# State-space steps: order of ScalarE's decays and VectorE's differences, and the bank of two second halves

### What does this kernel compute?

```python
proj = jnp.einsum('bsd,ed->bse', x, in_proj_w)
gate, hBC, dt = proj[..., :INTER], proj[..., INTER:INTER + CONV_DIM], proj[..., INTER + CONV_DIM:]
...
hBC = jax.nn.silu(jnp.transpose(xc, (0, 2, 1)))      # xc: causal conv of 4 taps, and its bias
...
L = jnp.exp(_segsum(A_dt))
Y_diag = jnp.einsum('bzlhn,bzshn,bhzls,bzshp->bzlhp', Cc, Bc, L, xch)
...
Y_off = jnp.einsum('bzlhn,bzhpn,bhzl->bzlhp', Cc, prev, jnp.exp(A_cum))
Y = (Y_diag + Y_off).reshape(b, s, H, P) + hs * D[None, None, :, None]
...
g = y * jax.nn.silu(gate)
gg = g.reshape(b, s, G, INTER // G)
var = jnp.mean(gg * gg, axis=-1, keepdims=True)
gg = gg * jax.lax.rsqrt(var + EPS)
out = gg.reshape(b, s, INTER) * norm_w
return jnp.einsum('bsi,oi->bso', out, out_proj_w)
```

### What was edited?

In a step that projects a pair, ScalarE's order was SiLU of the inputs, SiLU of both halves of the gate, Square of half 1 of pair n-1, decays; it becomes SiLU of the inputs, decays, SiLU of the gate's half 0, Square of half 1, SiLU of the gate's half 1. VectorE makes the second half of the differences ahead of the skip instead of at the step's end. The gate's second half, and C's, are multiplied into the bank `b_o`, which only the output projection used in the groups, in place of `b_first`, except for the pair that is projected in the tail; the SiLU and the taps of C's second half move into the tail. In the prologue two turned tiles swap banks, and VectorE's seven semaphores there become one that counts.

```diff
-    b_proj = ((b_first, b_second), (b_third, b_first))
...
-    ts_banks = (b_t, b_o, b_y, b_x, b_t)
...
+    ts_banks = (b_t, b_y, b_o, b_x, b_t)
...
-    def freed(u, z, h):
-
-
-        return (bank_free[(0, 1, 2, 0)[2 * z + h]], (u * 2 + 1, u + 1, u + 1, u * 2 + 2)[2 * z + h] + CREDIT)
+    def of_bc(r):
+        return isinstance(r, int) and r == 0
+
+    def in_tail(r):
+        return isinstance(r, int) and r == 1
+
+    def proj_bank(r, z, h):
+        return (b_first, b_second, b_third, b_first if in_tail(r) else b_o)[2 * z + h]
+
+    def freed(g, r, z, h):
+
+
+        half = 2 * z + h
+        if half == 3 and not in_tail(r):
+            return (bank_free[3], g * 8 + (1 if of_bc(r) else r) + CREDIT)
+        count = (g * 10 + (r + (1 if of_bc(r) or in_tail(r) else 2)), g * 9 + (r + 1), g * 9 + (r + 1), g * 10 + 3)[half]
+        return (bank_free[(0, 1, 2, 0)[half]], count + CREDIT)
 
...
-            def multiply(weights, z, u, h):
+            def multiply(weights, z, g, r, h):
                 w, at = weights[0], weights[1][z]
-                free, count = freed(u, z, h)
+                free, count = freed(g, r, z, h)
                 pe.wait_ge(free, count - 1)
                 cols = slice(h * HALF, (h + 1) * HALF)
                 passes = [ab for c_ in range(DC) for ab in split_passes(
                     w[:, at + c_, :], w[:, at + DC + c_, :], m.xh[:, c_, cols], m.xl[:, c_, cols])]
                 for i, (x, w_) in enumerate(passes):
-                    last = nc.tensor.matmul(b_proj[z][h][:, :], x, w_, start=i == 0, stop=i == len(passes) - 1)
+                    last = nc.tensor.matmul(proj_bank(r, z, h)[:, :], x, w_, start=i == 0, stop=i == len(passes) - 1)
                 last.then_inc(half_ready, 1)
...
                 if bc:
                     for h in range(2):
                         bc_silu(g + 1, 0, h)
-                    first_tap(u, 1, cv + 1, t0 + GROUPS, 0)
-                    first_tap(u, 1, cv + 1, t0 + GROUPS, 1)
+                    first_tap(*to, 1, cv + 1, t0 + GROUPS, 0)
+                    first_tap(*to, 1, cv + 1, t0 + GROUPS, 1)
                     square(g, j - 1, 1)
                     bc_silu(g + 1, 1, 0)
-                    bc_silu(g + 1, 1, 1)
                 else:
                     for h in range(2):
                         silu_pair(g, j + 1, 1 - k, h)
-                    for h in range(2):
-                        silu_gate(g, j + 1, 1 - k, h)
+                    decays(n + 1, 1 - k)
+                    silu_gate(g, j + 1, 1 - k, 0)
                     if not first:
                         square(g, j - 1, 1)
-                    decays(n + 1, 1 - k)
+                    silu_gate(g, j + 1, 1 - k, 1)
 
             def tail(g, more):
                 square(g, GP - 1, 0)
                 if more:
-                    for h in range(2):
-                        first_tap(g * 9 + 10, 0, g * 10 + 12, (g + 1) * GP, h)
+                    first_tap(g + 1, 1, 0, g * 10 + 12, (g + 1) * GP, 0)
                 square(g, GP - 1, 1)
                 if more:
+                    bc_silu(g + 1, 1, 1)
+                    first_tap(g + 1, 1, 0, g * 10 + 12, (g + 1) * GP, 1)
                     for h in range(2):
                         silu_pair(g + 1, 0, 0, h)
                     silu_gate(g + 1, 0, 0, 0)
@@ -1847,17 +1859,17 @@
 
         @block.vector
         def _(dve):
-            def add_taps(u, z, cv, t0, h):
+            def add_taps(g, r, z, cv, t0, h):
 
                 dve.wait_ge(acc_ready, cv * 2 + h + 1)
                 acc = conv[h][:, :].rearrange("p (b s) -> p b s", b=2)
-                src = b_proj[z][h][:, :].rearrange("p (b s) -> p b s", b=2)
+                src = proj_bank(r, z, h)[:, :].rearrange("p (b s) -> p b s", b=2)
...
                 if left:
                     if not bc:
                         differences(n + 1, 1 - k, 0)
-                    add_taps(u, 0, cv, t0, 0)
-                    add_taps(u, 0, cv, t0, 1)
+                    add_taps(*to, 0, cv, t0, 0)
+                    add_taps(*to, 0, cv, t0, 1)
+                    if not bc:
+                        differences(n + 1, 1 - k, 1)
                 skip(n, k, 0)
                 if bc:
-                    add_taps(u, 1, cv + 1, t0 + GROUPS, 0)
+                    add_taps(*to, 1, cv + 1, t0 + GROUPS, 0)
                 scale_off(n, k)
                 add_off(n, 0)
-                if bc:
-                    add_taps(u, 1, cv + 1, t0 + GROUPS, 1)
-                elif left:
-                    differences(n + 1, 1 - k, 1)
 
             def tail(g, more):
                 n = g * GP + GP - 1
                 skip(n, 1, 1)
                 add_off(n, 1)
                 if more:
-                    add_taps(g * 9 + 10, 0, g * 10 + 12, n + 1, 0)
-                    add_taps(g * 9 + 10, 0, g * 10 + 12, n + 1, 1)
+                    add_taps(g + 1, 0, 1, g * 10 + 11, g + (1 + PAIRS + GROUPS), 1)
+                    add_taps(g + 1, 1, 0, g * 10 + 12, n + 1, 0)
+                    add_taps(g + 1, 1, 0, g * 10 + 12, n + 1, 1)
                     mask_cb(g + 1, 0)
                     differences(n + 1, 0, 0)
```

More of the change, by code:

```diff
@@ L1332, in state_space @@
     half_ready = sem("half_ready")
-    bank_free = [sem(f"proj_bank_free{b}") for b in range(3)]
+    bank_free = [sem(f"proj_bank_free{b}") for b in range(4)]
     acc_ready, tap_done, act_done = sem("acc_ready"), sem("tap_done"), sem("act_done")
@@ L1371, in state_space @@
     neg_a = m.head[:, 2:3]
[L1372 to L1375, removed]
+    ts_abs, ts_exp, ts_relu, ts_log = (sem("ts_" + n) for n in ("abs", "exp", "relu", "log"))
+    ts_dve, ts_fixed, ts_sum = (sem("ts_" + n) for n in ("dve", "fixed", "sum"))
     ts_chunk0, ts_grow, ts_turned, ts_set = (
         sem("ts_" + n) for n in ("chunk0", "grow", "turned", "set"))
-    ts_banks = (b_t, b_o, b_y, b_x, b_t)
+    TS_ONE_PLUS, TS_LOST, TS_SOFT, TS_DT, TS_A_DT, TS_ACUM = 1, 3, 4, 5, 6, 6 + TT
+    ts_banks = (b_t, b_y, b_o, b_x, b_t)
     ts_proj = (b_y, b_x)
@@ L1462, in phase @@
                         load_growth(n + 2, j % 2)
-            sp.wait_ge(ts_acum, TT)
+            sp.wait_ge(ts_dve, TS_ACUM)
             sp.dma_start(acum_rows.rearrange("j e t -> (j e) t"), acum[:, :]).then_inc(stored, 16)
@@ L1557, in turn_steps @@
                     pe.wait_ge(ts_set, 1)
-                pe.wait_ge((ts_dt, ts_dt, ts_acum, ts_acum, ts_chunk0)[q], (1, 1, TT, TT, NB)[q])
+                pe.wait_ge((ts_dve, ts_dve, ts_dve, ts_dve, ts_chunk0)[q], (TS_DT, TS_DT, TS_ACUM, TS_ACUM, NB)[q])
                 src = (dt, dt, acum, acum, gated[:, 7, :])[q]
@@ L1568, in prologue @@
                     for h in range(2):
-                        multiply(weights, z, 0, h)
+                        multiply(weights, z, 0, 0, h)
                 weights = pair_weights(0, 0)
                 for h in range(2):
-                    multiply(weights, 0, 1, h)
-                multiply(weights, 1, 1, 0)
+                    multiply(weights, 0, 0, 1, h)
+                multiply(weights, 1, 0, 1, 0)
                 for q in range(4):
@@ L1578, in prologue @@
                 cb_products(0, 1)
-                multiply(weights, 1, 1, 1)
+                multiply(weights, 1, 0, 1, 1)
                 cb_products(0, 2)
             def step(g, j, k, first, left):
-                n, u = g * GP + j, g * 9 + j + 2
+                n, to = g * GP + j, (g + 1, 0) if is_last(g, j) else (g, j + 2)
                 turn_hs(g, j, k, 0, first)
@@ L1589, in step @@
                     w = bc_weights(g + 1) if is_last(g, j) else pair_weights(n + 1, 1 - k)
-                    multiply(w, 0, u, 0)
-                    multiply(w, 0, u, 1)
+                    multiply(w, 0, *to, 0)
+                    multiply(w, 0, *to, 1)
                 if first:
@@ L1595, in step @@
                 if left:
-                    multiply(w, 1, u, 0)
+                    multiply(w, 1, *to, 0)
                 if first:
@@ L1600, in step @@
                 if left:
-                    multiply(w, 1, u, 1)
+                    multiply(w, 1, *to, 1)
             def tail(g, more):
-                u, n = g * 9 + 10, g * GP + GP - 1
+                n = g * GP + GP - 1
                 outputs(n, 1, 1)
@@ L1607, in tail @@
                     w = pair_weights(n + 1, 0)
-                    multiply(w, 0, u, 0)
-                    multiply(w, 0, u, 1)
-                    multiply(w, 1, u, 0)
+                    multiply(w, 0, g + 1, 1, 0)
+                    multiply(w, 0, g + 1, 1, 1)
+                    multiply(w, 1, g + 1, 1, 0)
                     cb_products(g + 1, 0)
@@ L1620, in tail @@
                 if more:
-                    multiply(w, 1, u, 1)
+                    multiply(w, 1, g + 1, 1, 1)
                 pe.wait_ge(rstd_done, g + 1)
@@ L1676, in _, with first_tap, silu @@
         def _(act):
-            def first_tap(u, z, cv, t0, h):
```

(70 more changed lines are left out.)

### What did one profiled run look like?

One profiled execution on the slowest core, in us unless ns is written; L12 is line 12 of the kernel. 1 busy time (PEld: TensorE's weight loads), 2 busy tenths in 40 slices (PEclk: granted clock), 3 DMA queues, 4 the chain that ended last, 5 costly groups with the idle time before them and its releaser, 6 DMA issues.

```text
span 2680.5 us, 49745 instructions
## 1 busy us (share of the span) xinstructions
PE 2423.5 (90%) x14783; PEld 1224.1 (46%) x14783; DVE 1648.1 (61%) x2277; ACT 1423.2 (53%) x2074; POOL 1244.6 (46%) x1259
## 2 busy tenths in 40 slices
PE   5799999999999978798998998998998998989969
PEld 3244444444444424354555454454554554544544
DVE  4355655555566646566576576666665675765746
ACT  3355555555555541476376366375474563663742
POOL 2255455555555551066165274273362571661651
PEclk8799999999999988999999999999999999999989
DMA  4688888888888871154054153252251351450620
GB/s 107 196 218 236 234 237 233 238 242 232 235 232 234 239 213 46 50 136 126 20 138 108 32 136 90 61 132 73 67 144 47 88 136 35 117 125 20 134 60 32
DMA packets 398198, 367.31 MB, mean 137 GB/s; under 512 B 248930, under 2 KB 284338, under 8 KB 398146
## 3 DMA queue, kind: packets, MB, share of 16 engines
q1 hardware_dynamic: 365474, 252.87, 38.1%
q0 software_dynamic: 32672, 113.79, 13.2%
HBM read 178.86 MB, written 81.79 MB: 97 GB/s over the span
## 4 chain that ended last, share of the span: by engine, by line
PE 33%; issue 8%; POOL 6%; ACT 6%; DVE 4%; ACTq 1%; POOLq 1%; DVEq 0%
PE bank L1504 16%; PE bank L1642 10%; POOL g_t L2077 3%; ACT acum_slot L1708 2%; PE bank L1535 2%; POOL gated L2087 2%; DVE conv L1858 2%; PE bank L1524 2%; ACT y L1713 1%; ACT gated_h L1819 1%; ACT acum_slot L1705 1%; DVE gated L2047 1%; PE bank L1670 1%; DVE gated_l L2055 1%; PE bank L1626 1%
## 5 line engine op out<-in xcount | busy, mean ns | idle before, releaser
L1504 PE MATMUL bank<-xT_hi,w_pair 128*128 128x512 f16 x2048 | 654.1, 387 | 42.7 <-DVE conv L1858 42.7
L937 ACT ACTIVATE probs<-bank 128x512 f32<-128x512 f32 x512 | 304.9, 597 | 373.5 <-PE bank L856 368.6
L1858 DVE SCALAR_TENSOR_TENSOR conv<-bank,chan,conv 128x510 f32<-128x510 f32 (+2 forms) x480 | 352.1, 745 | 227.9 <-ACT conv L1682 201.1
L2077 POOL TENSOR_TENSOR g_t<-acum_slot,cb_diag 128x512 f32<-128x512 f32 x256 | 319.5, 1269 | 295.1 <-ACT acum_slot L1708 273.6
L1504 PE MATMUL bank<-xT_lo,w_pair 128*128 128x512 f16 x1024 | 395.9, 387 | 0.0
L989 DVE TENSOR_REDUCE neg_max<-bank 128x2 f32<-128x512 f32 x512 | 324.2, 685 | 115.9 <-PE bank L837 115.3
L1504 PEld LDWEIGHTS bank<-xT_hi,w_pair 128*128 128x128 f16 x2048 | 204.2, 100 | 292.7 <-issue 46.8
L1642 PE MATMUL bank<-wout,gated_h 128*128 128x512 f16 x1024 | 305.8, 380 | 18.4 <-DVE gated_l L2055 18.4
L2095 POOL TENSOR_TENSOR sq_sum<-sq_sum,y 128x512 f32<-128x512 f32 x128 | 163.2, 1275 | 196.1 <-ACT y L1713 195.9
L975 DVE SCALAR_TENSOR_TENSOR q_l<-bank,q_h 128x512 f16<-128x512 f32 x128 | 87.8, 686 | 196.6 <-ACT q_h L910 196.6
L837 PE MATMUL bank<-key_m,q_b 89*128 89x256 f16 x1024 | 169.7, 277 | 43.0 <-DMA q_a<-q_l 19.0
(11 more groups left out here) (214 smaller groups left out, 4218.8 us busy)
## 6 DMA issues: line engine op xcount, KB each, us to landing
acum_slot<-acum_rows SPq DMA_DIRECT2D x128, 512.0 KB, 4.1
pair_raw<-_L_attn_b_in_proj_w_dram POOLq DMA_DIRECT2D x64, 512.0 KB, 5.8
pair_cut<-w_pair POOLq DMA_DIRECT2D x64, 512.0 KB, 3.6
rope_raw<-in_L_attn_a_Wq_rope_dram SPq DMA_DIRECT2D x64, 256.0 KB, 5.4
out_raw<-L_attn_b_out_proj_w_dram POOLq DMA_DIRECT2D x64, 256.0 KB, 6.5
q_b<-q_h SPq DMA_DIRECT2D x128, 128.0 KB, 2.4
q_a<-q_h SPq DMA_DIRECT2D x128, 128.0 KB, 2.4
q_a<-q_l SPq DMA_DIRECT2D x128, 128.0 KB, 2.5
```

Source lines behind the costliest of these rows:

```text
L937: nc.scalar.activation(probs[u][:, :, :].rearrange("p e q -> p (e q)"), st_bank[u % 2][:, :], ACT.Exp, scale=EXP_SCALE).then_inc(exp_done, 1)
L1504: last = nc.tensor.matmul(b_proj[z][h][:, :], x, w_, start=i == 0, stop=i == len(passes) - 1)
L1858: nc.vector.scalar_tensor_tensor(acc[:, :, back:], src[:, :, 0:256 - back], chan[:, ds(t0, 1), 3 - back], acc[:, :, back:], ALU.mult, ALU. ...
L2077: nc.gpsimd.tensor_tensor(g_t[e][:, :], acum_k[k][:, e, h * HALF:(h + 1) * HALF], cb_diag[:, 4 * h:4 * h + 4, :].rearrange("p t l -> p (t ...
```

### How fast was the old version?

| what | before |
|---|---|
| median of 3 runs (lowest to highest) | 2684.2 us (2679.03 to 2690.38) |
| the profiled execution: its time, its span | 2682.07 us, 2680.5 us |
| TensorE matmul busy, share of the span | 2423.5 us, 90% |
| VectorE, ScalarE, GpSimd busy | 1648.1, 1423.2, 1244.6 us |
| granted TensorE clock, mean | 0.97 |
| one first tap (L1682), one tap of VectorE (L1858) | 766 ns, 745 ns |
| one `weigh` (L2077), one addition of squares (L2095) | 1269 ns, 1275 ns |

### What was predicted before the run?

TensorE was taken to bound the state-space steps, stopping in nearly every step for GpSimd's weighted matrices. 74 us lost to the new loop and 38 gained made 36 slower: 2720 us, range 2688 to 2748.

### Faster or slower?

New time over old: 1.0388, so slower.

The changed kernel takes 2789.36 us (median of 4 runs, 2783.45 to 2789.91), beside 2683.28 us before: a ratio of 1.0388, 95% interval 1.0361 to 1.0414, so 106 us slower. The profiled execution has a span of 2787.4 us and a mean granted clock of 0.953.

What follows compares the result with a forecast made beforehand.

Steps and rivals of the forecast that it cites:

- ScalarE's Square of half 1 behind the decays: Inner steps: the new order puts this Square behind the decays with GpSimd's order unchanged, closing a loop in every step.
- The banks: TensorE's bank wait of 42.7 us should go: about 32 gained in the tails; in the prologue perhaps 6 stay.
- The loop of one step: Inner steps: Square, GpSimd, taps, Exps and gate sum to 17.3 us, about 17.1 with overlaps; 9.3 lost per group, 74 over eight.
- VectorE's moved differences ... off this loop: Inner steps: VectorE's moved differences delay the skip by 1.2 us, which was claimed to lie off the loop.
- TensorE waits 2.6 us for the weighing from the third step on: Each group's inner steps: GpSimd's next weights stand behind the gating, so TensorE waits 2.6 us from the third step.
- The way to the other side: Inner steps: loop stays under TensorE's 14.5 us, some 85 us of waits go, kernel 2599; faster by over 0.5%: chance 0.12.

### Why was the prediction wrong in size and right in direction?

The forecast was 2720 us (range 2688 to 2748), slower by 36; measured were 2789.4, slower by 106. The main cause was the one forecast: **ScalarE's Square of half 1 behind the decays**. GpSimd adds that Square up ahead of gating the next half and weighing the next decays, and ScalarE's next Square and first tap, and VectorE's next skip, wait for GpSimd; so each inner step became one loop over three engines. With that one line put ahead of the decays, and all else as changed, the kernel took 2601.8 us, 188 less.

Point by point:

- **The banks: right, 38 us forecast, 45 measured.** With the new banks alone and both orders put back the kernel took 2639.8 us beside 2685.3. A group of eight steps with its tail fell by 5.9 us, where the wait in a tail of the kernel before had been 4.6. (The forecast's own terms, 32 us in the tails and 4.7 in the prologue, make 37.)
- **The loop of one step: right in kind, 17.1 to 17.3 us forecast, 18.95 measured.** This is the step that failed: the loop was summed with every instruction at its length in the trace of before, and without VectorE's differences. In the changed kernel these took 2.28 us in place of 1.21, for GpSimd weighed at that time, and at this length they stand on the loop. When the weighing was replaced by a write that reads nothing, all differences took 1.21 us again, the period was 17.5 us and the kernel took 2716.8 us, 73 less, against a miss of 69. 58 of the 73 are the shorter period of the inner steps; of the other 15 a part may come from the write, which takes 0.52 us where the weighing takes 1.27. That this run came within 4 us of the forecast is in part luck: its loop cost 77 us where 74 were forecast, and the banks gave 45 where 38 were.
- **Why they meet.** One event, the end of the addition of squares, releases both: VectorE makes the skip and adds the off-diagonal part, 1.3 us, and starts the differences; GpSimd gates, 1.2 us, and starts weighing. In the changed kernel's trace they start 0.25 us apart, at 2188.16 and 2187.91. Each order alone does a part of this. With ScalarE's new order and VectorE's old one the half ahead of the taps took 2.28 us in the inner steps and the other 1.22; with VectorE's new order and ScalarE's old one the moved half took 1.5 and the other 1.21, and the mean weighing 1.45 where it was 1.27. With both, either half takes 2.3.
- **The contention costs time only on the loop.** With the Square put ahead of the decays the differences still took 1.87 us in the mean, and that kernel is the fastest of all, at 2601.8 us.
- **"VectorE's moved differences ... off this loop": wrong at the length that they took.** The loop was drawn through gating, Square of half 0 and first tap. The skip of half 1 waits for the same addition, and behind it stand the first half of the differences, which was not moved, and then the taps. At 1.21 us both ways end nearly together (the first tap at 2189.48, the differences at 2188.16 + 1.21 = 2189.37); at 2.28 the way through VectorE ends last, and the taps start at 2190.36. The moved half, at 2.31 us, delays the second Relu by 0.65 us. At 1.21 us no Relu waited for it in an inner step.
- **VectorE's move helps here.** With ScalarE's new order and VectorE's old one the kernel took 2985.0 us. The moved half keeps TensorE out of the loop and saves 196 us of what ScalarE's order would have cost; with ScalarE's old order it is worth nothing (2642.1 beside 2639.8 us).
- **TensorE waits 2.6 us for the weighing from the third step on: nearly right.** It waited 3.3 us in the mean of 49 waits, and they rose from 57.6 to 159.8 us in all.
- **The way to the other side was real, but not in this order of work.** The forecast gave 2599 us if the loop stayed under TensorE's work; with the Square ahead of the decays it was 2601.8 us.

Sum in groups: the two orders cost 203.2 - 183.7 = 19.5 us in a group of eight steps with its tail. Five full periods of 18.95 - 15.4 = 3.55 us make 17.8 of them; the forecast had 9.3 in all.

In the changed kernel's trace the first weighing of the step ends at 2187.91 + 1.44 = 2189.35. Had the differences run their 1.21 us from there, they would have ended at 2190.56; they ended at 2190.44. The two weighings together took 3.65 us, 2.50 and a wait of 1.15. The Trainium skill says in "SBUF — State Buffer", "Who interferes with whom": a VectorE instruction with two inputs in SBUF and a GpSimd instruction that reads SBUF exclude each other, and the later one blocks until the first ends. By that rule the differences wait for the rest of the weighing that started 0.25 us ahead of them, and the second weighing waits for the differences; the trace agrees within 0.12 us. The Trainium skill also says there that a `tensor_scalar` can take the pair of ports in its two-port modes; where the differences were replaced by the subtraction of a constant, the trace agrees (0.68 us alone, 1.75 in the median).

A table load took 1.28 us in every trace, and 1.29 us lay between its start and that of the Exp behind it. The Trainium skill puts a switch at about 2.66 us in "ScalarE: Activation LUTs", "What ACT_TABLE_LOAD costs", with the drain that goes with it; the measurement decides here, and no row here shows such a drain.

### What carries over to other kernels?

Before an instruction is moved later on its engine, list who waits for its result, follow those engines in their program order, and see whether they come back to the engine that was rearranged: such a loop sets the period, however idle each engine is. Here a small result that two engines need (0.6 us of Square) had to go ahead of a long block (6.6 us of decays and loads) that nobody needed yet. When a loop links VectorE and GpSimd, lengths from the old trace need not hold: two operations released by one event start together, and if they exclude each other, they take the sum of their lengths. Here two weighings and one half of the differences took 3.65 us from the first start to the last end, where their lengths sum to 2.50 + 1.21 = 3.71. Look at means and single steps for this, as the median can hide it: with VectorE's order alone the median weighing was 1.27 us and the mean 1.45.

### What did the runs show of the hardware?

- A VectorE subtraction of 128 by 1024 fp32 with both inputs in SBUF took 1.21 us beside an idle or only writing GpSimd, and 2.28 us in the median in the changed kernel, beside one that multiplied two SBUF tiles; the GpSimd product of 128 by 512 got longer too (1.27 to 1.61 us in the mean, 2.28 at most). The profile counts this as busy time of the longer instruction: VectorE and GpSimd each show 2.0 us more busy time in a step, for the same work.
- The taps, which read one input from TensorE's output memory and one from SBUF, stayed at 744 ns in the mean through all this (745 before).
- A loop that leaves TensorE idle costs it its clock as well: with ScalarE's order alone the mean granted clock was 0.923 against 0.97, and 12 matmuls of 512 columns took up to 4.71 us against 2.70. TensorE had stood idle 6.05 us for the weighing just before (timeline of TensorE, then the windows view, where the third number from the end is the granted clock):

```profile
2179.61 1.98 PE L1546 MATMUL bank<-g_t,xdt 128*64 128x128 f32 x16 [6.05 <-POOL g_t L2089]
```
```profile
2179.60:2185.50 5.90, 5.89 (x26) 3.06 (x27) 3.94 (x6) 2.21 (x3) 5.85 (x5) 0.50 0.59 133
2186.00:2190.00 4.00, 4.00 (x26) 2.59 (x25) 2.25 (x3) 0.19 (x1) 0.00 (x0) 1.00 0.47 147
```

  The matmuls started 0.40 to 0.43 us apart in the first stretch, at a granted clock of 0.50 (1.2 GHz), and 0.21 to 0.22 in the second, at 1.00 (2.4 GHz). The changed kernel shows the same in its inner steps (0.51 in 2191.6 to 2197.5 us, behind an idle time of 4.3 us), but there TensorE is not on the loop.
